# Second attention's keys and values computed in the first experts' openings; its projection makes only queries, by groups of two batches

## The edit

Key and value products of batch b stand in the opening of first expert b (8 batches, 8 experts), after the down product of the expert before; their high and low halves, the splits of the context and the stores to scratch stand there on the other engines. The second projection becomes `project_q`: queries only, both transposes of a group first, the next group's sum and statistics after the second batch's low half. Keys of batches 0 to 2 are loaded from scratch behind the query stores.

```diff
+def project_q(nc, tag, x_sb, ctx_sb, ident, wqh, wql, src, bqk, operands, placed):
+            def _(sp):
+                sp.dma_start(raw[:], src.rearrange("(c p) n -> p c n", p=P)).then_inc(w_in, 16)
...
+                for b in range(B):
+                    # stores of qh[u], ql[u]: direct for b < DIRECT, else to scratch
...
+                    if b <= DIRECT:
+                        operands.load(sp, b, (1,))
...
+            def _(pool):
+                pool.memset(ones[:], 1.0).then_inc(ones_made, 1)
+                for g in range(GROUPS):
+                    for t in range(GT * g, GT * (g + 1)):
+                        for r in range(RANKS):
+                            pool.indirect_dma_start(
...
+            def _(dve):
...
+                total(0)
+                norm.statistics(dve, x_sb, 0)
+                for b in range(B):
+                    u, i = b % 2, b // 2
+                    dve.wait_ge(xh_ready[u], i + 1)
+                    wait(dve, q_mm[u], i)
+                    dve.tensor_tensor(xl[u][:], pt[u][:], xh[u][:], ALU.subtract).then_inc(xl_ready[u], 1)
+                    dve.wait_ge(qh_ready[u], 2 * i + 2)
+                    wait(dve, q_stored[u], stored_by(i))
+                    for j in range(2):
+                        dve.scalar_tensor_tensor(out=ql[u][:, j, :], in0=pq[u][:, j, :], scalar=bqk_sb[:, j:j + 1],
+                                                 in1=qh[u][:, j, :], op0=ALU.add, op1=ALU.subtract).then_inc(ql_ready[u], 1)
+                    if u == 1 and b + 1 < B:
+                        total(i + 1)
+                        norm.statistics(dve, x_sb, i + 1)
...
+            def _(act):
...
+                normalise(0)
+                for b in range(B):
+                    u, i = b % 2, b // 2
+                    act.wait_ge(xt_ready[u], i + 1)
+                    wait(act, q_mm[u], i)
+                    act.activation(xh[u][:], pt[u][:], ACT.Copy).then_inc(xh_ready[u], 1)
+                    if u == 0:
+                        normalise(b + 1)
+                    act.wait_ge(q_mm[u], i + 1)
+                    wait(act, q_stored[u], stored_by(i))
+                    for j in range(2):
+                        act.activation(qh[u][:, j, :], pq[u][:, j, :], ACT.Identity,
+                                       bias=bqk_sb[:, j:j + 1]).then_inc(qh_ready[u], 1)
+                    if u == 1 and b + 1 < B:
+                        normalise(b + 1)
...
+            def _(pe):
...
+                for b in range(B):
+                    u, i = b % 2, b // 2
+                    if u == 0:
+                        transposes(b)
+                        transposes(b + 1)
+                    if b == 0:
+                        pe.wait_ge(w_lo, 1)
+                    pe.wait_ge(xl_ready[u], i + 1)
+                    wait(pe, ql_ready[u], 2 * i)
+                    for j in range(2):
+                        done = three_products(
+                            pe, pq[u][:, j, :],
...
+class Context:
+    # one buffer each: ch, cl, kh, kl, and banks pk, pv
+    def split(self, pool, b):
+        wait(pool, self.v_mm, b)
+        c = self.c_sb[:, :, b * S:(b + 1) * S]
+        pool.tensor_copy(self.ch[:], c).then_inc(self.ch_ready, 1)
+        pool.wait_ge(self.ch_ready, b + 1)
+        pool.tensor_tensor(self.cl[:], c, self.ch[:], ALU.subtract).then_inc(self.cl_ready, 1)
+    def products(self, pe, b):
+        if b == 0:
+            pe.wait_ge(self.w_lo, 2)
+        pe.wait_ge(self.cl_ready, b + 1)
+        wait(pe, self.kl_ready, 2 * b)
+        # 12 matmuls for keys into pk, then k_mm
+        wait(pe, self.v_ready, TB * b)
+        # 12 matmuls for values into pv, then v_mm
+    def high(self, act, b):
+        act.wait_ge(self.k_mm, b + 1)
+        wait(act, self.k_stored, 32 * b)
+        # kh, two halves
+    def low(self, dve, b):
+        dve.wait_ge(self.kh_ready, 2 * b + 2)
+        wait(dve, self.k_stored, 32 * b)
+        # kl, two halves
+        dve.wait_ge(self.v_mm, b + 1)
+        # va, two tiles
...
 def experts(...):
                     def opening(e, q):     # sync
                         if e >= 1:
+                            context.store(sp, e - 1)
                             store(q - 1)
...
+                def opening(e, q):          # gpsimd
+                    pair(e, q)
+                    if plain and e + 1 < B:
+                        context.split(pool, e + 1)
...
                     transposes(q + 1)       # tensor, opening
                     if e >= 1:
                         down(e - 1, before)
+                    if context is not None:
+                        context.products(pe, e)
...
                     pair(e, q, split=e + 1 < NE)    # scalar, opening
+                    if context is not None:
+                        context.high(act, e)
...
                     pair(e, q, split=e + 1 < NE)    # vector, opening
+                    if context is not None:
+                        context.low(dve, e)
```

More of the change, by code:

```diff
@@ L156, with __init__ @@
 class Operands:
-    def __init__(self, m, parts):
-        self.parts = parts
+    def __init__(self, m, parts, direct_k=DIRECT):
+        self.parts, self.direct_k = parts, direct_k
         self.qs = [m.sb(f"qs{n}", [P, NP, S], F32R) for n in range(NBUF)]
@@ L177, in stack, with load @@
                 sp.dma_start(bufs[b % NBUF][row:row + HD, :, :].bitcast(F32), src).then_inc(done, 16)
-    def load(self, sp, b):
-        for n, done in enumerate((self.q_in, self.k_in)):
+    def load(self, sp, b, which=(0, 1)):
+        for n in which:
+            done = (self.q_in, self.k_in)[n]
             for j in range(2):
@@ L192, in wait @@
     def wait(self, eng, b):
[L193 to L196, removed]
+        for done, direct in ((self.q_in, DIRECT), (self.k_in, self.direct_k)):
+            loads = b // NBUF + (b % NBUF >= direct)
+            if loads:
+                eng.wait_ge(done[b % NBUF], 96 * loads)
 def three_products(pe, out, lhs, rhs, terms, start, stop):
@@ L208, in three_products, with project @@
     return last
-def project(nc, tag, x_sb, c_sb, ctx_sb, va, ident, his, los, srcs, bqk, bv, operands, first=None, placed=None):
+def project(nc, tag, x_sb, c_sb, ctx_sb, va, ident, his, los, srcs, bqk, bv, operands, first):
     H = B // 2
@@ L221, in project @@
         parts = operands.parts
-        terms = [[ctx_sb[:, GT * n:GT * (n + 1), :] for n in range(GROUPS)],
-                 [operands.qs[2 + n // 2][:, GT * (n % 2):GT * (n % 2 + 1), :].bitcast(F32) for n in range(GROUPS)]]
-        raw = m.sb("raw", [P, FC * nw, D]) if placed is not None else ctx_sb
+        raw = ctx_sb
         raws = [raw[:, FC * n:FC * (n + 1), :] for n in range(nw)]
@@ L284, in tokens @@
                     x = x_sb[:, GT * g:GT * (g + 1), :]
-                    if first is not None:
-                        sp.dma_start(x, rows(first[0], g)).then_inc(x_in[g], 16)
+                    sp.dma_start(x, rows(first[0], g)).then_inc(x_in[g], 16)
                 weight(0)
-                if first is not None:
-                    context(0)
+                context(0)
                 weight(1)
@@ L297, in _ @@
                     tokens(g)
-                    if first is not None:
-                        context(g)
+                    context(g)
                 for n in range(3, nw):
@@ L328, in _ @@
             def _(pool):
[L329 to L336, removed]
                 for b in range(B):
                     u, i = b % 2, b // 2
[L340 to L343, removed]
+                    pool.wait_ge(c_in[i], 16)
                     wait(pool, v_mm[u], i)
@@ L350, in _ @@
                     if b == 0:
-                        if first is not None:
-                            identity(pool, ident, zeroed).then_inc(ident_made, 1)
+                        identity(pool, ident, zeroed).then_inc(ident_made, 1)
                         pool.memset(ones[:], 1.0).then_inc(ones_made, 1)
@@ L361, in total @@
                 def total(g):
[L363 to L370, removed]
+                    dve.wait_ge(x_in[g], 16)
                 def low(n, i, u):
@@ L387, in values @@
                             bvb[:].rearrange("p (h d) -> p h d", h=NH), ALU.add).then_inc(v_ready[u], 1)
-                if first is not None:
-                    dve.memset(va[:, :, :, HD:VW], 1.0).then_inc(va_ones, 1)
+                dve.memset(va[:, :, :, HD:VW], 1.0).then_inc(va_ones, 1)
                 split(0)
@@ L488, in _ @@
                 of_context(0, 0)
-                if first is not None:
-                    pe.wait_ge(ident_made, 1)
+                pe.wait_ge(ident_made, 1)
                 def batches(i, last):
@@ L507, in _, with stored_by, total, normalise @@
                 rounds(batches)
+def project_q(nc, tag, x_sb, ctx_sb, ident, wqh, wql, src, bqk, operands, placed):
+    GT = NT // GROUPS
+    slots, share, where = placed
+    with Mem(nc, tag) as m:
```

(146 more changed lines are left out.)

68 lines of the change are left out of this document (66 added, 2 removed).

## What the kernel has to compute

```python
x = x + attn0(layernorm(x), ctx, ctx)     # q@Wq, k@Wk, v@Wv, softmax, @Wo
x = x + experts0(layernorm(x))            # top 2 of 8, inner 256, silu(gate)*up
# attn1: q = heads(layernorm(x) @ Wq + bq)
#        k = heads(ctx @ Wk + bk);  v = heads(ctx @ Wv + bv)
#        softmax(q k / 4) v, no output projection
x = x + attn1(layernorm(x), ctx)
x = x + experts1(layernorm(x))            # up to 6 of 8, inner 672
```

## Where the time went without the edit

| what | value |
|---|---|
| median of 3 runs | 1111.05 us (1106.04 to 1116.7) |
| the profiled execution | 1115.6 us, span 1113.8 us, mean granted clock 0.848 |
| first experts, first to last gate/up product | 274.7 to 402.0 us |
| first work of the second projection's block | 416.3 us |
| query products of the second projection | 444.0 to 502.9 us |
| first and last score product of the second attention | 507.7 and 618.3 us |
| busy in the span: TensorE, VectorE, ScalarE, GpSimd | 885.0, 693.8, 509.1, 330.5 us |

### One profiled run, no edit

One profiled execution on the slowest core, in us unless ns is written; L12 is line 12 of the kernel. 1 busy time (PEld: TensorE's weight loads), 2 busy tenths in 40 slices (PEclk: granted clock), 3 DMA queues, 4 the chain that ended last, 5 costly groups with the idle time before them and its releaser, 6 DMA issues. The chain is left out here.

```text
span 1113.8 us, 21058 instructions
## 1 busy us (share of the span) xinstructions
PE 885.0 (79%) x7061; PEld 771.5 (69%) x7061; DVE 693.8 (62%) x1650; ACT 509.1 (46%) x1177; POOL 330.5 (30%) x372
## 2 busy tenths in 40 slices
PE   6869998674888844577999967239999999999995
PEld 5856565663778744566666556139999999999994
DVE  6877683565565534777588365936666566656553
ACT  4526567241443412342467634215555555545442
POOL 3230000101233227610011110753444444544443
PEclk9968799955999995786599765559999999999997
DMA  9878740840343325967684044003244244242223
GB/s 247 243 133 110 96 59 3 282 144 19 124 131 119 110 69 126 156 210 124 83 115 60 2 161 153 0 20 107 41 119 120 43 114 120 43 117 46 43 38 42
DMA packets 79401, 113.95 MB, mean 102 GB/s; under 512 B 10076, under 2 KB 67548, under 8 KB 77020
## 3 DMA queue, kind: packets, MB, share of 16 engines
q1 hardware_dynamic: 64668, 87.81, 33.2%
q0 software_dynamic: 14656, 25.18, 11.8%
HBM read 66.56 MB, written 39.71 MB: 95 GB/s over the span
## 5 line engine op out<-in xcount | busy, mean ns | idle before, releaser
L205 PE MATMUL m1experts_pg<-m1experts_xh,m_gh 128*128 128x256 f32 x616 | 174.4, 283 | 7.8 <-DVE m1experts_xl L1727 4.2
L207 PE MATMUL m1experts_pg<-m1experts_xl,m_gh 128*128 128x256 f32 x616 | 172.8, 280 | 0.0
L206 PE MATMUL m1experts_pg<-m1experts_xh,m_gl 128*128 128x256 f32 x616 | 172.6, 280 | 0.0
L1542 POOL DMA_INDIRECT out<-m1experts_ys,m1experts_sidx x56 | 90.4, 1615 | 120.8 <-DMA out<-m1experts_ys,m1experts_sidx 91.9
L205 PEld LDWEIGHTS m1experts_pg<-m1experts_xh,m_gh 128*128 128x128 f32 x616 | 116.4, 189 | 11.0 <-DVE m1experts_xl L1727 6.0
L207 PEld LDWEIGHTS m1experts_pg<-m1experts_xl,m_gh 128*128 128x128 f32 x616 | 116.5, 189 | 0.0
L206 PEld LDWEIGHTS m1experts_pg<-m1experts_xh,m_gl 128*128 128x128 f32 x616 | 116.5, 189 | 0.0
L647 DVE TENSOR_REDUCE a1attend_mx<-a1attend_sc 128x2 f32<-128x512 f32 x128 | 79.5, 685 | 23.4 <-PE a1attend_sc L577 23.3
L647 DVE TENSOR_REDUCE a0attend_mx<-a0attend_sc 128x2 f32<-128x512 f32 x128 | 79.5, 685 | 22.8 <-PE a0attend_sc L577 22.8
L1681 ACT ACTIVATE m1experts_sg<-m1experts_pg 128x256 f32<-128x256 f32 x140 | 53.2, 380 | 85.1 <-PE m1experts_pg L207 76.4
L1740 DVE TENSOR_TENSOR m1experts_hl<-m1experts_hf,m1experts_hh 128x256 fp32r<-128x256 f32 x140 | 59.4, 424 | 50.9 <-ACT m1experts_hh L1688 50.9
(11 more groups left out here) (364 smaller groups left out, 2441.7 us busy)
## 6 DMA issues: line engine op xcount, KB each, us to landing
m_graw<-in_gu SPq DMA_DIRECT2D x8, 1344.0 KB, 6.3
placed<-all_zeros SPq DMA_DIRECT2D x2, 3968.0 KB, 20.2
placed<-m0experts_ys SPq DMA_DIRECT2D x20, 256.0 KB, 2.4
m_draw<-in_dn SPq DMA_DIRECT2D x8, 640.0 KB, 7.7
m_graw<-in_gu SPq DMA_DIRECT2D x8, 512.0 KB, 3.7
a0heads_qs<-qh SPq DMA_DIRECT2D x24, 128.0 KB, 4.4
a0heads_ks<-kh SPq DMA_DIRECT2D x24, 128.0 KB, 7.5
a1heads_qs<-qh SPq DMA_DIRECT2D x24, 128.0 KB, 4.2
```

The lines of the kernel that those rows point to most:

```text
L205: pe.matmul(out, lh, rh, start=start and a == 0, stop=False)
L206: pe.matmul(out, ll, rh, start=False, stop=False)
L207: last = pe.matmul(out, lh, rl, start=False, stop=stop and a == n - 1)
L1542: pool.indirect_dma_start(out=acc[t % len(acc)], out_offset=bass.IndirectOffsetOnAxis(ap=sidx[:, t:t + 1], axis=0), in_=ys[:, t, :], in_of ...
```

## On the chip

Slower: a run takes 1.5% more time than it did.

The changed kernel takes 1129.4 us (median of 4 runs, 1122.8 to 1132.0) beside 1112.1 us (4 runs, 1106.0 to 1116.7) for the kernel before: a ratio of 1.015, 95% interval 1.008 to 1.022, so slower by about 17 us; whether by as much as 2% the interval leaves open. A ratio and its interval compare only the undisturbed (fast) executions of the two kernels while a median takes them all, so a ratio isn't always the quotient of two medians. The profiled execution took 1131.95 us, span 1130.1 us, clock 0.829.

What follows compares the result with a forecast made beforehand. TensorE's work was taken to bound neither stage: waits for gathered rows pace the experts, a ScalarE, VectorE and TensorE alternation the projection. 1111 + 14 (experts) + 11 (projection) = 1136 us, 8 in 10 between 1110 and 1158.

Steps and rivals of the forecast that it cites:

- experts' term: First experts: 192 added matmuls take 24.8 us, waits for gathered rows hide 11 us, so the stage lengthens by 14 us.
- serial order of the new projection: Second projection: sum and statistics (6.9 us) follow the previous group's last low half; period about 22 us, scores 11 us later.
- lower clock: Second projection: TensorE, busy a third of each period, was expected at the lower clock (0.59 in the old opening).
- strongest way to the other side: Full clock in projection: period 19 us, scores near 508; with experts +5 and attention saving 17, 1099 us; faster by over 1%: 0.17.
- The key loads behind the query stores have slack: Second attention: key loads from scratch, issued behind the query stores, were said to have slack; no time was added for them.
- Attention was said to be unchanged: Second attention itself, behind the projection: claimed unchanged, with no term in the sum.

## Looking back

### Why the prediction was right, and which terms were off

The forecast was 1136 us, slower by about 25; measured were 1129.4 us, slower by 17. Its direction held, and so did the two mechanisms it named, matmuls that fill waits in the experts and a serial chain in the projection. The experts' term was more than twice what it measured and lacked one part.

**The main cause, the serial order of the new projection, was forecast and is shown.** The prediction said that the next group's sum and statistics, 6.9 us, now come only after the previous group's last low half, that a period would be about 22 us and the first scores 11 us later. Measured: periods of 21.0, 21.7 and 21.6 us (15.9 to 18.4 before), and the stretch from the block's first work to the first scores grew from 91.4 to 101.9 us, 10.5 us, although 192 matmuls had left it. What they gave back is small: with the sum and statistics put back into VectorE's wait behind the first x low half, near their old place, the stretch from the first normalisation to the first scores took 68.2 us, and 70.1 us in the kernel before, which made keys and values there too. With only the sum and statistics put back behind the first x low half it fell to 88.8 us, by 13.1 us; with them divided between VectorE's two waits (4.9 and 4.0 us) two of the three periods fell to 13.3 and 13.8 us. That the forecast of 11 us came so near 10.5 is in part luck, as its terms missed both ways. The first normalisation was to come 2.6 us sooner and came 0.5 us sooner, because a table load of 1.3 us now stood in the chain; three periods were to take 66 us and took 64.3; the rest was to take 18 us and took 16.8.

**The lower clock was forecast, and is the smaller part.** The clock of the stretch was 0.55, where the old one had 0.76. Filled with matmuls that nothing reads, TensorE ran there at 0.88, and the stretch shortened by 3.8 us, to 98.1 us. A store wait of 7.8 us, 5 us longer than the wait in its place in the other groups, hid a part, so the clock is worth up to about 9 us here, an estimate. The order's 13.1 us were measured under the same bound: with it mended ScalarE waited 8.9 us for that store, some 4.5 us longer than it waited in the groups before and after. The shortest stretch of all, 82.1 us with the order mended and the key loads issued later, ran at the lowest clock, 0.50. The prediction's strongest way to the other side, a period of 19 us at full clock and scores 11 us earlier, had the right size for a period (19.1 us in the one with full clock and no store wait), but the filled stretch was still 6.7 us longer than the old one's 91.4.

**The step that was mis-sized is the experts' term.** The prediction had 24.8 us of matmuls less 11 us of hidden waits, so 14 us. The stage grew by 5.5 us (127.1 to 132.6), and by 6.4 us with the old projection left behind it. From the traces: the matmuls follow each other at 0.117 us, not 0.129, which was busy time over count in a window with gaps, where the last matmul before each gap counts with its whole length: 22.5 us. TensorE's wait for gathered rows fell from 16.3 to 8.4 us, 7.9 us hidden, not 11. And the prediction had no term for the clock: the mean over the experts rose from 0.93 to 0.99, that is from about 18 to 3 us at the lower of the two levels; at that level matmuls stand 0.213 us apart, so those 15 us give back up to 7 us. The whole closes: TensorE's busy time grew by 14.7 us, 7.8 us less than the 22.5, and its idle time fell by 9.2 us (21.3 to 12.1), the 7.9 us among them; 14.7 - 9.2 is the measured 5.5. That the 7.8 us are the clock's is worked out, not isolated by a run. That the room was used up is shown: the same matmuls issued twice cost 22.7 us more, their full price.

**"The key loads behind the query stores have slack" held only because the chain was slow.** In the changed kernel ScalarE's wait of 4.1 us for a store delayed it by about 0.1 us. Once the order was mended, the same store held the chain 9.7 us; with the key loads three batches later, 3.5 us. These loads, 128 KB each, took a median of 17.4 us to land in the mended order, and the DMA engines were busy most of the stretch:

```profile
a1heads_ks<-kh SPq DMA_DIRECT2D x12, 128.0 KB, 17.4
```

The Trainium skill, "DMA: Bandwidth & Descriptors", section "Queues, rings and completion order", says that each DMA engine consumes a ring's descriptors in order, though a later one may finish its write before an earlier one. By that, stores issued behind loads on the same issuing engine's rings start behind them. The two runs agree, as the wait fell by 6.2 us when the loads were issued later; they don't separate this order from a mere sharing of the DMA engines' time.

Attention was said to be unchanged, and was: 239.4 us before and 239.7 us after, up to the second experts, which took 348.1 us in both.

### What to carry to other kernels

Work moved into another stage's waits is cheap up to the size of those waits and at full price beyond, and it may pay back a little more by keeping TensorE's clock up; work taken out of a stage that is a chain through several engines gives back only what it added to the chain. Write down the chain of one period before removing work from it, and put what an engine must do for the next round into its waits of this round. When such a chain gets shorter, look for the next bound that it had covered, here a store behind loads that nobody needed yet.

### What the runs showed of the hardware that was not expected

The second attention, the same instructions in every kernel, comes in two lengths. From its first score product to the second experts' first gate/up product it took 239.1 to 239.9 us in six of the eight traces, the kernel before's among them, and 226.5 and 226.3 us in two (with the matmuls that nothing reads, and with the late key loads). The windows from the first score product, first the changed kernel, then that with the late key loads:

```profile
523.70:543.70 20.00, 18.19 (x78) 14.74 (x80) 17.63 (x30) 4.49 (x7) 0.00 (x0) 0.50 0.50 75
543.70:563.70 20.00, 20.00 (x140) 13.29 (x141) 11.37 (x20) 10.51 (x21) 0.00 (x0) 0.50 0.85 111
563.70:583.70 20.00, 19.75 (x177) 12.36 (x178) 14.35 (x27) 10.64 (x21) 2.18 (x3) 0.78 0.60 79
```

```profile
509.70:529.70 20.00, 18.18 (x78) 14.72 (x80) 17.69 (x30) 4.46 (x8) 0.00 (x0) 0.50 0.51 75
529.70:549.70 20.00, 19.79 (x176) 12.86 (x174) 14.26 (x26) 11.66 (x23) 0.73 (x1) 0.77 0.86 111
549.70:569.70 20.00, 18.59 (x204) 12.24 (x203) 16.83 (x32) 13.92 (x28) 2.18 (x3) 1.00 0.79 115
```

TensorE is busy 18 to 20 of each 20 us, and the clock goes from 0.50 to 1.00 some 20 us later in the first. It isn't the matmuls that nothing reads, since the kernel with the late key loads has none. What decides it stays open. It is one reason why one total can't be read for a difference of 1%: the total of 1117.1 us with the matmuls that nothing reads holds 13 us of this. Another is the stretch ahead of the first experts' first gate/up product, which none of the edits to the changed kernel touch: it ended between 268.6 and 280.7 us.

Taking the splits off GpSimd freed VectorE: before, four sums that ran beside GpSimd's cast and subtraction took 3.04 us, and four with GpSimd only issuing gathers took 1.69 us in the kernel after.

```profile
443.64 3.04 DVE L367 SCALAR_TENSOR_TENSOR all_x<-a_ctx,all_share,all_x 128x256 f32<-128x256 f32 x4 [1.50 <-DMA a1heads_qs<-placed,all_where]
444.36 0.63 POOL L347 CAST a1project_ch<-attn_c 128x512 fp32r<-128x512 f32 x1 [1.67 <-PE a1project_pv L207]
445.07 1.33 POOL L349 TENSOR_TENSOR a1project_cl<-attn_c,a1project_ch 128x512 fp32r<-128x512 f32 x1
```

The Trainium skill, "SBUF — State Buffer", section "SBUF: two separate sides", states an exclusive lock on a port pair, which a VectorE operation with two SBUF inputs and a GpSimd operation that reads SBUF hold for a whole instruction each. These rows agree as far as they go: four sums that otherwise need about 1.7 us took 3.04 us. They don't show the lock itself.
